# Graph attention stack on one core: normalisation of the first three graphs on VectorE, a third output bank, eps inside the aggregation, later weights

**Profiler page.** How to read it: one execution, slowest core, us unless ns; L and a number is a source line. 1 busy time by engine, 2 the same in 40 slices (tenths; PEclk the granted TensorE clock), 3 DMA queues, 4 the chain that set the end, 5 groups by cost and what they waited for, 6 DMA issues and landing times.

```text
span 297.7 us, 8186 instructions
## 1 busy us (share of the span) xinstructions
PE 279.9 (94%) x2250; PEld 259.4 (87%) x2250; DVE 261.3 (88%) x1355; ACT 260.2 (87%) x849; POOL 224.8 (76%) x363
## 2 busy tenths in 40 slices
PE   1899999999998999999999999999999899999992
PEld 1799998888987999998888999998888799999991
DVE  2689999888888898999999999988888889799995
ACT  3799997799999985899999889799999998589993
POOL 4987777676776999987768787777677699997800
PEclk9999999999999999999999999999999999999997
DMA  6925555310000000011111660000000000001223
GB/s 185 356 72 160 166 166 148 116 47 0 2 1 2 0 3 1 3 36 55 53 57 53 191 204 1 3 1 2 0 3 0 3 1 0 2 3 36 74 72 107
DMA packets 15949, 17.77 MB, mean 60 GB/s; under 512 B 2720, under 2 KB 11808, under 8 KB 15904
## 3 DMA queue, kind: packets, MB, share of 16 engines
q1 hardware_dynamic: 15072, 17.11, 18.2%
q10 hardware_dynamic: 832, 0.13, 0.3%
HBM read 13.05 MB, written 4.19 MB: 58 GB/s over the span
## 4 chain that ended last, share of the span: by engine, by line
PE 67%; DVE 20%; ACT 6%; issue 3%; DMA 1%; ACTq 0%; DVEq 0%
PE bank L929 19%; PE bank L875 9%; PE bank L880 9%; DVE pT L644 6%; PE bank L851 6%; PE bank L823 5%; PE bank L914 5%; PE bank L900 4%; DVE result L687 4%; DVE st L574 3%; PE bank L926 3%; PE bank L888 2%; PE bank L882 2%; PE bank L838 2%; DVE expy L678 2%
## 5 line engine op out<-in xcount | busy, mean ns | idle before, releaser
L346 POOL TENSOR_TENSOR rs<-ve,minus_half 128x2 f32<-128x2 f32 x128 | 89.9, 702 | 53.7 <-DVE ve L588 51.9
L929 PE MATMUL bank<-val,pT 128*128 128x129 f32 x512 | 74.7, 275 | 0.0
L929 PEld LDWEIGHTS bank<-val,pT 128*128 128x128 f32 x512 | 67.9, 193 | 0.0
L360 POOL TENSOR_TENSOR h<-h,rs 128x256 f32<-128x256 f32 x96 | 59.8, 623 | 0.1
L644 DVE SCALAR_TENSOR_TENSOR pT<-bank,val,edgesT 128x256 f32<-128x256 f32 x128 | 55.8, 478 | 3.7 <-PE bank L888 3.4
L574 DVE BATCH_NORM_STATS2 st<-x 128x6 f32<-128x128 f32 x192 | 44.3, 272 | 0.0
L851 PE MATMUL bank<-w_gat,hT 128*128 128x131 f32 x256 | 42.2, 288 | 0.3 <-ACT hT L447 0.2
L354 POOL TENSOR_TENSOR h<-x,mv 128x256 f32<-128x256 f32 x64 | 39.9, 623 | 2.5
L479 ACT ACTIVATE val<-bank,val 128x128 f32<-128x128 f32 x128 | 41.3, 391 | 0.0
L926 PE MATMUL bank<-ident,vsum 128*128 128x128 f32 x128 | 35.5, 278 | 3.3 <-DVE x L670 1.0
L823 PE MATMUL bank<-ident,h 128*128 128x128 f32 x192 | 38.5, 283 | 0.0
(11 more groups left out here) (80 smaller groups left out, 664.8 us busy)
## 6 DMA issues: line engine op xcount, KB each, us to landing
edges<-in_adj SPq DMA_DIRECT2D x32, 256.0 KB, 3.5
xin<-in_x SPq DMA_DIRECT2D x32, 128.0 KB, 2.7
out_x<-result SPq DMA_DIRECT2D x32, 128.0 KB, 1.7
w_rel<-in_L_gnn_weight SPq DMA_DIRECT2D x1, 256.0 KB, 3.5
w_gat<-in_L_gnn_W ACTq DMA_DIRECT2D x2, 64.0 KB, 3.4
a_rel<-in_L_gnn_a SPq DMA_DIRECT2D x4, 0.5 KB, 4.3
bias<-in_L_gnn_bias SPq DMA_DIRECT2D x1, 64.0 KB, 3.6
a_gat<-in_L_gnn_a ACTq DMA_DIRECT2D x2, 1.0 KB, 3.5
```

Of the source, the lines that this page charges most:

```text
L346: pool.tensor_tensor(rs[:, g % WIDE], ve[:, g % WIDE], minus_half[:, :], ALU.pow).then_inc(rs_ready, 1)
L360: pool.tensor_tensor(h[:, n % HS, :, 0:D], h[:, n % HS, :, 0:D], rs[:, g % WIDE, :].rearrange("p (t o) -> p t o", o=1).to_broadcast([P, T, ...
L929: last = pe.matmul(bank_o(n)[:, t], pT[:, n % 4, u, t * P:(t + 1) * P], values[:, u], start=(u == 0 and layer == 1), stop=(u == T - 1), sk ...
```

**Old kernel.**

| what | value |
|---|---|
| time, median of 3 runs | 299.49 us (299.09 to 300.0) |
| time of the profiled execution | 299.55 us |
| its span | 297.7 us |
| granted TensorE clock, mean | 0.994 |
| busy TensorE, VectorE, ScalarE, GpSimd | 279.9, 261.3, 260.2, 224.8 us |
| chain of waits by engine | TensorE 67%, VectorE 20%, ScalarE 6%, issue 3%, DMA 1% |
| TensorE busy in 5 to 10, 10 to 15 and 15 to 20 us | 2.64, 4.84, 5.00 us |
| TensorE busy in 120 to 160 us | 37.93 of 40 us |
| TensorE, VectorE, ScalarE busy in 280 to 290 us | 10.00, 9.53, 10.00 us |

**Task.**

```python
def _layernorm(x, axis=-1, eps=1e-05):
    m = jnp.mean(x, axis=axis, keepdims=True)
    v = jnp.var(x, axis=axis, keepdims=True)
    return (x - m) / jnp.sqrt(v + eps)
...
    # _L0_gnn_ref, and _L3_gnn_ref with elu around the result
        Wh = jnp.einsum('bni,io->bno', h, W)
        s1 = Wh @ a1
        s2 = Wh @ a2
        e = s1[:, :, None] + s2[:, None, :]
        e = jnp.where(e > 0, e, ALPHA * e)
        e = jnp.where(adj > 0, e, NEG_BIG)
        attention = jax.nn.softmax(e, axis=-1)
        h_prime = jnp.einsum('bij,bjo->bio', attention, Wh)
...
    # _L1_gnn_ref, scores by relation
            s = jnp.einsum('bid,bjd->bij', hidden * a, hidden)
            return jax.nn.leaky_relu(s, LEAKY_SLOPE)
        alpha = jnp.where(adj == 1, e0, NEG_INF)
...
        alpha = jax.nn.softmax(alpha, axis=-1)
        return jnp.matmul(alpha, hidden)
...
    # _L2_gnn_ref
        h = jnp.einsum('rbnm,bmd->rbnd', masks, x)
        y = jnp.einsum('rbnd,rdo->bno', h, weight)
        return y + bias
...
    h = jnp.maximum(_layernorm(x, axis=-1), 0.0)
    x = x + _L0_gnn_ref(h, adj, L0_gnn_W, L0_gnn_a)
    h = jnp.maximum(_layernorm(x, axis=-1), 0.0)
    x = x + _L1_gnn_ref(h, adj, L1_gnn_a0, L1_gnn_a1, L1_gnn_a2, L1_gnn_a3)
    h = jnp.maximum(_layernorm(x, axis=-1), 0.0)
    x = x + _L2_gnn_ref(h, L2_gnn_adj, adj, L2_gnn_weight, L2_gnn_bias)
    h = jnp.maximum(_layernorm(x, axis=-1), 0.0)
    x = x + _L3_gnn_ref(h, adj, L3_gnn_W, L3_gnn_a)
```

**Change tried.**

- The first three graphs of layer 0 are centred and scaled on VectorE, in one step for each half (`center_early`), in place of the two GpSimd passes.
- The statistics tile has a third group of three numbers beside the two that the statistics write, with D * EPS in its last place; the aggregation reads all nine, and the step that added eps is gone.
- A third bank (bank 1) holds the output products of some units of layer 3. In exchange, transposed h has bank 0 alone, and transposed edges bank 1.
- The weights of the second graph attention are loaded by the SyncE queue after the third x. Their preparation stands among the steps of graphs 4, 6 and 7 of layer 0, and the check of norms later on VectorE.
- Lags and list orders of all four engine programs are new. ScalarE's `elu_parts` waits for the result of four units before.

```diff
--- before.py
+++ after.py
@@ -24,6 +24,7 @@
 
 
 SLOTS = 8
+EARLY = 3
 HS = 12
 XS = 12
 WIDE = 16
@@ -36,8 +37,8 @@
 UNIT = {unit: n for n, unit in enumerate(ORDER)}
 COUNTS = {layers: list(itertools.accumulate(int(layer in layers) for layer, _ in ORDER))
           for layers in (ALL, ATTEND, GATS, MULTI_REL, RGCN_REL, NOT_LAST, FIRST, LAST)}
-LAG_MAX = 14
-SP_LAG = 8
+LAG_MAX = 12
+SP_LAG = 10
 
 
...
@@ -45,21 +46,21 @@
     return COUNTS[layers][n]
 
 
-def banks_of_hT():
-
-    bank, after, edgesT_after, last, turn = {}, {}, {}, [None, None], 0
+def banks_of_o():
+
+    least_used, last, bank, after = [6, 7, 1], {}, {}, {}
     for n, (layer, _) in enumerate(ORDER):
-        if layer == 0:
-            bank[n], after[n], edgesT_after[n] = 0, last[0], last[1]
-            last = [("hT", n), ("edgesT", n)]
-        elif layer != 2:
-            bank[n], after[n] = turn % 2, last[turn % 2]
-            last[turn % 2] = ("hT", n)
-            turn += 1
-    return bank, after, edgesT_after
-
-
-HT_BANK, HT_AFTER, EDGEST_AFTER = banks_of_hT()
+        third = layer == 3 and (n + 6 >= len(ORDER) or ORDER[n + 6][0] == 3)
+        bank[n] = next(b for b in least_used if b != 1 or third)
+        after[n] = last.get(bank[n])
+        last[bank[n]] = n
+        least_used.remove(bank[n])
+        least_used.append(bank[n])
+    return bank, after
+
+
+O_BANK, O_AFTER = banks_of_o()
+THIRD = [n for n in range(len(ORDER)) if O_BANK[n] == 1]
 ATTENDING = [n for n, (layer, _) in enumerate(ORDER) if layer in ATTEND]
 TWO_BEFORE = dict(zip(ATTENDING[2:], ATTENDING))
...
@@ -126,9 +127,8 @@
         h = sb("h", [P, HS, T, 1 + D])
         xb = sb("xb", [P, SLOTS, T, D])
         result = sb("result", [P, SLOTS, T, D])
-        st = sb("st", [P, WIDE, T, 6])
+        st = sb("st", [P, WIDE, T, 9])
         mv = sb("mv", [P, WIDE, T, 2])
-        ve = sb("ve", [P, WIDE, T])
         rs = sb("rs", [P, WIDE, T])
...
@@ -182,11 +183,11 @@
         ps_z = bank[2][:, :].rearrange("p (t n) -> p t n", t=T)
         ps_p = bank[3][:, :].rearrange("p (t n) -> p t n", t=T)
         ps_o = bank[4][:, 0:T * D].rearrange("p (t d) -> p t d", t=T)
-        ps_w = [bank[6], bank[7]]
+        ps_w = bank[6]
         ps_rel = bank[5][:, 0:N].bitcast(bf16).rearrange("p (t n) -> p t n", t=T)
 
         def bank_x(n):
-            return bank[HT_BANK[n]][:, 0:N]
+            return bank[0][:, 0:N]
 
         def bank_edgesT(n):
             return bank[1][:, 0:N].bitcast(bf16).rearrange("p (t n) -> p t n", t=T)
@@ -204,7 +205,7 @@
             return bank[4 + nth(ATTEND, n) % 2][:, :].rearrange("p (t n) -> p t n", t=T)
 
         def bank_o(n):
-            return bank[6 + n % 2][:, 0:T * (1 + D)].rearrange("p (t c) -> p t c", t=T)
+            return bank[O_BANK[n]][:, 0:T * (1 + D)].rearrange("p (t c) -> p t c", t=T)
 
...
@@ -285,6 +287,9 @@
                 sp.dma_start(xin[:, k].rearrange("p t d -> p (t d)"), x_v[k]).then_inc(x_loaded[k], 16)
                 if 1 <= k <= SLOTS:
                     load_first(k - 1)
+                if k == 2:
+                    sp.dma_start(w_gat[1][:, 0:D], w3).then_inc(gat_loaded[1], 16)
+                    sp.dma_start(a_gat[1][:, :], a3.rearrange("(c p) o -> p (c o)", c=2), allow_slow_non_contiguous=True).then_inc(gat_loaded[1], 16)
             for r, m in enumerate((m0, m1, m2, m3)):
                 sp.dma_start(a_rel[:, r:r + 1], m.rearrange("(p o) -> p o", o=1)).then_inc(loaded, 16)
             sp.dma_start(w_rel[:, :, :], w2.rearrange("r i o -> i r o")).then_inc(loaded, 16)
...
@@ -334,7 +339,9 @@
             pool.memset(minus_half[:, :], -0.5).then_inc(ident_ready, 1)
             pool.memset(ones[:, :], 1.0).then_inc(ident_ready, 1)
             pool.memset(h[:, :, :, D:D + 1], 1.0).then_inc(ident_ready, 1)
-            pool.wait_ge(ident_ready, 7)
+            pool.memset(st[:, :, :, 6:8], 0.0).then_inc(ident_ready, 1)
+            pool.memset(st[:, :, :, 8:9], D * EPS).then_inc(ident_ready, 1)
+            pool.wait_ge(ident_ready, 9)
 
             def inverse_deviation(n, layer, g):
                 k = g % SLOTS
@@ -342,12 +349,13 @@
 
                     pool.wait_ge(loaded, WEIGHTS)
 
-                pool.wait_ge(ve_ready, nth(ALL, n))
-                pool.tensor_tensor(rs[:, g % WIDE], ve[:, g % WIDE], minus_half[:, :], ALU.pow).then_inc(rs_ready, 1)
+                pool.wait_ge(mv_ready, nth(ALL, n))
+                pool.tensor_tensor(rs[:, g % WIDE], mv[:, g % WIDE, :, 1], minus_half[:, :], ALU.pow).then_inc(rs_ready, 1)
 
             def subtract_mean(n, layer, g):
                 k = g % SLOTS
-
+                if n < EARLY:
+                    return
                 pool.wait_ge(rs_ready, nth(ALL, n))
                 if n >= HS:
                     pool.wait_ge(o_put, nth(ALL, n - HS))
@@ -356,7 +364,9 @@
 
             def scale_deviation(n, layer, g):
                 k = g % SLOTS
-                pool.wait_ge(less_mean, nth(ATTEND, n))
+                if n < EARLY:
+                    return
+                pool.wait_ge(less_mean, nth(ATTEND, n) - EARLY)
                 pool.tensor_tensor(h[:, n % HS, :, 0:D], h[:, n % HS, :, 0:D],
                                    rs[:, g % WIDE, :].rearrange("p (t o) -> p t o", o=1).to_broadcast([P, T, D]),
                                    ALU.mult).then_inc(centered, 1)
@@ -370,12 +380,11 @@
                                    bias[:, :].rearrange("p (o d) -> p o d", o=1).to_broadcast([P, T, D]),
                                    ALU.add).then_inc(xb_ready, 1)
 
-            pipeline([(inverse_deviation, 8, FIRST), (inverse_deviation, 8, LAST),
-                      (scale_deviation, 9, LAST), (inverse_deviation, 8, MULTI_REL),
-                      (scale_deviation, 9, FIRST), (subtract_mean, 8, FIRST),
-                      (inverse_deviation, 8, RGCN_REL), (subtract_mean, 8, LAST),
-                      (subtract_mean, 8, MULTI_REL), (scale_deviation, 9, MULTI_REL),
-                      (add_bias, 8, RGCN_REL)])
+            pipeline([(inverse_deviation, 8, MULTI_REL), (inverse_deviation, 8, LAST),
+                      (scale_deviation, 9, LAST), (add_bias, 10, RGCN_REL), (subtract_mean, 8, LAST),
+                      (scale_deviation, 9, FIRST), (inverse_deviation, 8, FIRST),
+                      (inverse_deviation, 8, RGCN_REL), (scale_deviation, 9, MULTI_REL),
+                      (subtract_mean, 8, MULTI_REL), (subtract_mean, 8, FIRST)])
 
 
...
@@ -410,25 +419,29 @@
                 act.activation(gpT[:, :, :], ps_p, ACT.Copy).then_inc(g_step, 1)
 
 
-            for i, (w, a) in enumerate(((w0, a0), (w3, a3))):
-                act.dma_start(w_gat[i][:, 0:D], w).then_inc(gat_loaded[i], 16)
-                act.dma_start(a_gat[i][:, :], a.rearrange("(c p) o -> p (c o)", c=2), allow_slow_non_contiguous=True).then_inc(gat_loaded[i], 16)
-            act.wait_ge(ident_ready, 7)
+            act.dma_start(w_gat[0][:, 0:D], w0).then_inc(gat_loaded[0], 16)
+            act.dma_start(a_gat[0][:, :], a0.rearrange("(c p) o -> p (c o)", c=2), allow_slow_non_contiguous=True).then_inc(gat_loaded[0], 16)
+            act.wait_ge(ident_ready, 9)
             act.activation(junk[:, 0:1], ones[:, :], ACT.Exp)
-            for i in range(2):
+            def scale_a(i):
                 act.wait_ge(gat_loaded[i], GAT_WEIGHTS)
                 act.activation(a_four[i][:, 0:1], a_gat[i][:, 1:2], ACT.Copy)
                 act.activation(a_four[i][:, 1:2], a_gat[i][:, 0:1], ACT.Copy, scale=1 - SLOPE)
                 act.activation(a_four[i][:, 2:3], a_gat[i][:, 1:2], ACT.Copy, scale=SLOPE - 1)
                 act.activation(a_four[i][:, 3:4], a_gat[i][:, 1:2], ACT.Copy, scale=SLOPE).then_inc(a_scaled, 1)
+
+            def take_wT(i, b):
                 act.wait_ge(wT_done, i + 1)
-                act.activation(w_gatT[i][:, :], ps_w[i][:, 0:D], ACT.Copy).then_inc(wT_ready, 1)
-            for i in range(2):
+                act.activation(w_gatT[i][:, :], b[:, 256:256 + D], ACT.Copy).then_inc(wT_ready, 1)
+
+            def take_wa(i, b):
                 act.wait_ge(wa_done, i + 1)
-                act.activation(w_gat[i][:, D:D + 4], ps_w[i][:, 256:260], ACT.Copy).then_inc(constants, 1)
-            for i in range(2):
-                last = act.activation(norms[:, 2 * i:2 * i + 2], ps_w[i][:, 256:258], ACT.Square)
-            last.then_inc(norms_ready, 1)
+                act.activation(w_gat[i][:, D:D + 4], b[:, 500:504], ACT.Copy).then_inc(constants, 1)
+                act.activation(norms[:, 2 * i:2 * i + 2], b[:, 500:502], ACT.Square).then_inc(norms_ready, 1)
+
+            scale_a(0)
+            take_wT(0, ps_w)
+            take_wa(0, ps_w)
 
             def normalize(n, layer, g):
                 k = g % SLOTS
@@ -441,6 +454,17 @@
             def take_hT(n, layer, g):
                 k = g % SLOTS
                 act.wait_ge(hT_put, nth(ATTEND, n))
+                if ORDER[n] == (0, 4):
+
```

(147 more changed lines are left out.)

**Effect.** New time over old: 0.9834, so faster.

| | before | changed kernel |
|---|---|---|
| time, median of 4 executions | 299.43 us (299.09 to 300.0) | 294.49 us (294.4 to 294.67) |
| ratio, 95% interval | | 0.9834 [0.9817, 0.9851] |
| profiled execution, and its span | 299.55, 297.7 us | 294.49, 292.6 us |
| busy TensorE, VectorE, ScalarE, GpSimd | 279.9, 261.3, 260.2, 224.8 us | 277.1, 256.2, 258.9, 222.5 us |

A forecast was written before the change was run, and what follows sets the result against it. TensorE, busy almost without a break (94%), was taken as the bound, with gains at the two ends and in VectorE's losses. 2.4 + 1.0 + 0.5 = 3.9 us, less about 0.7, took 299.5 to 296.3 us, between 293.2 and 299.9.

The forecast's parts named there:

- the start: Start of the kernel: first transpose of h near 5.9 us in place of 8.64, of which 2.4 us is gained.
- VectorE's lost step: Middle: the addition of eps leaves VectorE, 10 us of its own time, of which some 1 us is seen as gain.
- the third bank: End of the kernel: a third bank lets the last output product start earlier, a gain of 0.5 us.
- the reordered steps: Taken off the summed gain for the new order of steps: a loss of about 0.7 us.
- The rival: Layers 1 and 3: one bank for transposed h loses 8 us, time 303 us; slower by over 0.3% given 0.14.

The follow-up runs named there:

- eps fold alone: Kernel before with nine-number statistics carrying D * EPS and no step that adds eps, all else as before: 302.19 us, ratio 1.0097.
- start alone: Kernel before with the first three graphs centred on VectorE and the second graph attention's weights loaded by SyncE's queue and prepared later: 299.15 us, ratio 0.9975.
- lists and eps: Kernel before with the new lists and lags, transposed h in bank 0 alone, and eps folded into the aggregation: 298.75 us, ratio 0.9968.
- all but the lists: Changed kernel with the lists and lags of all engines put back to those of the kernel before: 300.95 us, ratio 1.0046.

**Why the prediction was right, and where its steps were not.**

The forecast was 296.3 us, faster, from 2.4 us at the start, 1.0 for VectorE's lost step, 0.5 for the third bank and a loss of 0.7 from the reordered steps. Measured were 294.49 us, ratio 0.9834 [0.9817, 0.9851]. Direction and range held; most terms were of another size, and one had the wrong sign.

**The main cause** is not one part of the change but the new lists and lags fitted to the other parts. With the lists of before put back into the changed kernel it took 300.95 us, so they are worth 6.5 us there, and the other parts without them made the kernel 1.3 us slower than before. But the new lists on the kernel before (transposed h in one bank, as they need) took 303.41 us against 299.68, and TensorE then stood 2.0 us for VectorE at the end of layer 0. With the lists new, the other parts pay: eps in the aggregation 4.1 us (298.56 with the eps step put back), the start 3.0 us (298.75 without start and third bank, 295.71 with the start), the third bank 1.2 us (295.71 without it). Under the old lists they do not: the eps fold alone took 302.19 us, 2.5 more, and the start alone 299.15, 0.5 less. These are worths in two surroundings and do not add up; the path that does is 299.6, lists and eps 298.75, start 295.71, third bank 294.49. Which of the four engines' lists or lags does most was not measured, nor what ScalarE's new wait for the result of four units before does.

The time at which a graph's new x (in layer 3: its result) is written shows where it happens, from the traces, against the kernel before:

| layer, graph | before, us | changed | start alone | eps fold alone | lists and eps | all but the lists |
|---|---|---|---|---|---|---|
| 0, 0 | 19.21 | -1.3 | -1.2 | -0.1 | +1.7 | -2.5 |
| 1, 8 | 80.38 | -1.4 | -1.0 | 0.0 | +1.3 | -1.8 |
| 3, 8 | 149.02 | -3.6 | -1.4 | +1.0 | -0.5 | -1.5 |
| 0, 24 | 180.40 | -3.7 | -0.4 | +2.4 | -0.6 | -0.4 |
| 1, 24 | 221.55 | -3.5 | -0.5 | +2.3 | -0.5 | -0.6 |
| 3, 31 | 294.46 | -5.1 | -0.4 | +4.1 | -0.8 | +1.2 |

These are the profiled executions. That of the fold alone took 303.59 us, above the median of 302.19, so its +4.1 at the end stands for a loss of 2.5 in the median; the others lie within 0.4 us of theirs. The new lists show two sides. They cost 1.7 us at the first graph when only the fold stands beside them, and 1.2 in the changed kernel against the one with all but the lists: with their lags TensorE transposes h of five graphs before its first output product, with the old ones of four, and in these two kernels that product starts at 14.89 and 12.98 us. They win more than that back in the passages from layer 1 through layer 2 into layer 3: against the kernel with all but the lists, the changed one gains 2.5 us between graph 8 of layer 1 and graph 8 of layer 3, 1.2 more to graph 24 of layer 0, and 2.6 between graph 24 of layer 1 and graph 24 of layer 3. In the two passages TensorE stands still for 1.0 and 1.7 us less; the rest of the gain there shows in no wait of TensorE's and stays open.

**Start: mechanism right, size unsettled by its surroundings.** The first transpose was forecast for 5.9 us and came at 5.63, the second for about 8 and came at 7.92. Two reasons in it were off. GpSimd's first power was taken to start at 4.65 us as before, but without the eps step ahead of it it started at 4.23. And the x that lands at 6.33 us, which the second graph was said to wait for, is the third graph's, as two x are issued together and the second graph's statistics ran at 3.97 already. Of the 3.0 us by which the first transpose came earlier, 1.3 are left when the first graph is through. The forecast took off 0.3 us, for edges and x that come no sooner; but with the old lists in the changed kernel 2.5 are left there, so most of what is missing goes with the new order and its lags. Under the new lists the start is worth 3.0 us at the first graph and 3.1 at the end. Alone, under the old lists, it brings 1.0 to 1.5 us up to layer 3 of the first block and 0.4 from graph 24 on: edges of the second block are fetched when its first graphs are done, and 1.9 us of ScalarE's time go in two waits for them at 167 to 171 us, where the old list masks edges ahead of its copy of transposed h. In the changed kernel the same wait is 0.3 us, and the gain stays.

**VectorE's lost step: the term that was worst sized.** Forecast was a gain of 1.0 us, from VectorE's share of the chain. Alone it cost 2.5 us, though VectorE's busy time fell by 5.4. In the trace nothing is lost up to layer 2 of the first block; the 4.1 us of that execution fall in three places. At the entry into layer 3, once a block, 0.9 and 1.2 us go; by the end of the layer they have become 0.6 and 1.6. There VectorE's first ELU step of the layer took 1.45 us in place of 0.4, as it ran beside two passes of GpSimd's (0.61 us each), which no longer wait for a power that waits for eps; 20 of the 32 ELU steps ran beside a pass, in the kernel before one did, and all 32 took 18.2 us in place of 13.3. The third place, 1.8 us between graphs 19 and 24 of layer 0, is another matter: ScalarE waited 2.6 us, in two times, for edges, as with the start alone. A filler of the same size in place of the eps step did not help (303.56 us; 1.0 and 1.2 us go again at the entries into layer 3), so it was not VectorE's lighter load that did it. That GpSimd's earlier passes did it is read from the rows; no run held the passes back. The aggregation of nine numbers (32.4 against 30.4 us busy) costs nothing that shows in layers 0 to 2, where the two traces stay within 0.4 us in the first block.

Under the new lists the lost step is worth four times the forecast, as VectorE sets the pace at the end of layer 0: with the step put back TensorE stood 2.04 us for it at 50 us, against 0.8, and then ran for a stretch at a granted clock of 0.51. By the first graph of layer 1 that trace was 3.6 us behind the changed kernel's. With the new lists alone and with the fold added to them the two traces part by 3.0 us at the same graph.

**Reordered steps: wrong sign.** A loss of 0.7 us was set down, with no row behind it. Put back into the changed kernel, the old lists cost 6.5 us. One thing they do shows in TensorE's list: at the passage from layer 1 to layer 2 the old one puts an output product straight behind the transpose of its probabilities, and waits 0.8 us for the copy, once a block; the new one has layer 2's gather in between, and busy TensorE in the 40 us around it goes from 39.19 to 40.00. The two waits are 1.6 of the 6.5 us. Nor can the entry be moved by itself: moving just that product to the end of the old list took 308.09 us, as VectorE, in the order of its own list, then waited 21.8 us for it.

**Third bank: right, too small.** Forecast 0.5 us, measured 1.2; it acts in the last graphs, as forecast.

**The rival** (with one bank for transposed h, a third of ScalarE's copy shows on TensorE in 64 units, 8 us, and the time is 303) did not come: TensorE waited for that copy four times, 1.6 us in all. By its own terms it comes to 64 times 0.137, or 8.7 us, and a time of 304.3. What the one bank costs the new lists was not measured apart.

That 3.9 us less 0.7 lay near the 4.9 measured is thus partly luck: a gain of 1.0 stood for one of 4.1, and a loss of 0.7 for the new order, which made the others pay.

**What to carry to other kernels.**

Where every engine runs a fixed order and three of the four are near 90% busy, a part and the order belong together: time a part both ways, alone on the old order and taken out of the new one, before its worth is believed. Do not price a new order as a small loss for want of a row; look at each passage between stages for a product that stands right behind what it waits for, and for a step that asks for a load before it can be there. A step removed from one engine also moves the start of another's, so look at what will then run side by side.

**What the runs showed of the hardware.**

- VectorE's step with two inputs in SBUF (`expy<-expy,relu_y`) is held up by GpSimd's 128x256 passes. With eps in the aggregation alone, from the trace, min/median/max in ns, first this step, then the one that reads a PSUM bank and `edgesT`:

```profile
L678 DVE SCALAR_TENSOR_TENSOR expy<-expy,relu_y x32: 403/454/1452, 125.0 to 297.5; 128x256 f32<-128x256 f32 x32
```

```profile
L644 DVE SCALAR_TENSOR_TENSOR pT<-bank,val,edgesT x128: 459/475/485, 12.7 to 293.8; 128x256 f32<-128x256 f32 x128
```

  The second never gets longer, though 99 of its 128 ran beside a pass. The Trainium skill, page "GPSIMD Engine Reference", section "Specifications", says that GpSimd's SBUF interfaces are shared with VectorE, with contention for VectorE instructions that have two SBUF inputs; these rows agree, 1452 ns against 403.

  Who comes first shows in the rows. An ELU step that starts while a pass runs ends 0.28 us after that pass: five of them in that trace took 0.57 us beside a pass that ended 0.29 us after their start. If a second pass follows at once, it ends 0.3 us after the second, which gives the 1.45. If the two start together it can be the pass that is held up, as in the changed kernel:

```profile
132.58 0.90 POOL L362 TENSOR_TENSOR h<-x,mv 128x256 f32<-128x256 f32 x1
132.59 0.41 DVE L709 SCALAR_TENSOR_TENSOR expy<-expy,relu_y 128x256 f32<-128x256 f32 x1
```

- A wait of 2.04 us of TensorE, at 50 to 52 us in the kernel with the eps step put back, was followed by a granted clock of 0.63 and 0.51 in the next 4 us, close to the lower level of 1.2 GHz, and by 1.00 again. Two score products (`bank<-hT,haT`) took 1.06 us in this stretch and 0.60 at full clock. The kernel with the new lists alone, where the wait is 2.0 us as well, shows the same once, 0.50 at 56 to 58 us; the changed kernel, whose wait there is 0.8 us, does not. Of the ten executions with the eps step put back four had a mean clock of 0.989 to 0.991 and took 299.7 to 300.14 us, and six one of 0.994 to 0.997 and 297.97 to 298.57. The profiled one is among the four, so some 1.5 us for one such stretch is an estimate from these times; that the six had no such stretch is not shown. The changed kernel showed 0.993 to 0.994 in all.
